# Half of the hidden products read their low parts first, and VectorE, GpSimd do their side work at other places

## The chip, the cores and the metric

One core of a Trainium2 chip runs one program. The metric is the device time of that program in microseconds, the median of several runs; lower is better.

## The reference

The input is 16 tiles of 512 tokens with 256 features. Every tile goes through a layer norm, and its result `xn` feeds two branches that are added to the input:

```python
xn = _layernorm(x, axis=-1)
x = x + attn(xn) + ffn(xn)

# attn: 16 heads of 16, linear attention
q, k = elu(q) + 1, elu(k) + 1
kv = einsum('bhnd,bhnv->bhdv', k, v); k1 = k.sum(axis=2)
out = einsum(q, kv) / clip(sum(q * k1), 1e-6)
out = layernorm(out @ W_proj.T + b_proj) * gamma + beta + xn
# ffn, widths 256 -> 1024 -> 1024 -> 1024 -> 256
h = silu(xn @ w1.T * s1) * (xn @ w2.T * s2)
h = gelu(h @ h1.T * s1h)
h = gelu(h @ h2.T * s2h)
return h @ w3.T * s3
```

The five feed-forward matrices hold -1, 0 and 1 only, and each has a vector of scales. All is float32.

## The kernel before

**Tiles.** The 16 tiles are done one after the other. Tile 0 has a body of its own (`first_body`, with plain block products); tiles 1 to 15 run `body(t, more)`, 1 to 14 in a hardware loop, the last with `more` false. Each engine has its own program, written out by hand in the order in which it is to run, and the engines meet through counting semaphores. There is no scheduler.

**High and low parts.** For float32 precision each activation is split: ScalarE writes a high part in fp32r (`hi_of_block`, `hi_of_difference`), and VectorE then writes the rest in 16 bits (`lo`). A product needs both: a matmul of fp32r data with fp32r weights, and a matmul of the fp16 low part with the upper halves of the same weights, read as bf16. The profile shows them as f32 and f16 matmuls.

**Products.** The two hidden layers (1024 x 1024) are done by a seven-product block scheme (in place of eight). A layer is four "sets" `s`, done in two pairs: pair 0 (`s` = 0, 1) is the first hidden layer and reads the groups G0, G1 in `operands_a`; pair 1 (`s` = 2, 3) is the second and reads H0 (`operands_b`) and H1 (`operands_a`). `products(t, pair, i, parts)` runs product `i` of both sets of a pair: 16 matmuls with one part, then 16 with the other. `HI_FIRST` is `(0, 1)`, `LO_FIRST` is `(1, 0)`. The order is 1, 5, 6, 7, 2, 3, 4. The block that a product reads is `X_OF`: 1 reads B11, 2 B21, 3 B22, 4 T4, 5 T1, 6 T2, 7 T3, where T1 to T4 are differences of blocks, made by GpSimd for G (`t1` to `t4` there) and by VectorE for H.

**Banks.** The results of a set go through three PSUM banks. A product that begins in a bank waits until the former content is read: product 7 for `add_u`, 4 for `add_w`, 3 for `add_c22`. These sums on VectorE feed the GELUs on ScalarE.

**Weights.** The block weights of all products lie in device memory and are loaded into a ring of seven places. GpSimd issues the loads: `refill(t, turn, g)` waits until the products that read part `g` of the ring are done. `refill(t, 2, 1)` brings the weights of product 2 of pair 1, `refill(t, 2, 2)` those of product 3. Between the refills GpSimd computes the reciprocal roots of the two layer norms: `ln1(t + 1)` and `inverse_root(t, 1, ...)`; the latter waits for VectorE's `ln2_stats(t)`, the statistics of the projected attention output.

**Checks.** The 16 low bits of all weights are tested on the way, in tiles 1 to 14, six pieces a tile. SyncE's `load_piece(t - 1, j)` brings piece `j` into the one buffer `raw_weights` once VectorE's `check_piece(t - 1, j - 1)` has read the piece before; `check_piece(t - 1, j)` waits for its load.

**End of a tile.** After the products TensorE runs the `q_step` and `kv_step` of the next tile around the `out_group`s. `kv_step(t + 1, 2)` and `(t + 1, 3)` wait until VectorE's `z_step` 0 and 1 have read their banks.

The names `LO` and `HI` list the order in which low and high parts are made; from it follow the numbers that waits use.

Of the kernel before, what the change touches and what calls it, by code (L numbers as in the profile page):

```python
# [128 lines left out]
HI_FIRST, LO_FIRST = (0, 1), (1, 0)  # L129
# [19 lines left out]
LO = ("G0B11", "G0T1", "G0T2", "G1B11", "G1T1", "G0T3", "G1T2", "G1T3", "G0B21", "G1B21", "G0B22", "G1B22", "G0T4", "G1T4",  # L149
      "H0B11", "H1B11", "H0T1", "H1T1", "H0T2", "H1T2", "H0B22", "H1B22", "H0T3", "H1T3", "H0B21", "H1B21", "H0T4", "H1T4",  # L150
      "O0C22", "O1C22", "O0C11", "O1C11", "O0C12", "O1C12", "O0C21", "O1C21")
# [27 lines left out]
def block_kernel(nc, H, w_ffn, w_attn, vecs, rows, consts, out):  # L179
# [393 lines left out]
    with block:  # L573
# [163 lines left out]
        def _(pool):  # L737
# [7 lines left out]
            def inverse_root(t, which, var, root):  # L745

                pool.wait_ge(var.sem, var.at(t, 1))
                tt(rstd[which][:], vare[which][:], power[:], ALU.pow).then_inc(root.sem, 1)
                pool.wait_ge(root.sem, root.at(t, 0))
                tt(shift[which][:], mean_neg[which][:], rstd[which][:], ALU.mult).then_inc(root.sem, 1)  # L750
# [76 lines left out]
            def body_of(first):  # L827

                def body(t, more):
# [19 lines left out]
                    if more:  # L849
                        ln1(t + 1)  # L850
                    inverse_root(t, 1, ln2_var, ln2_root)
                    if filling:
                        refill(t, 1, 2)
                        refill(t, 1, 3)
                        refill(t, 2, 0)
                        refill(t, 2, 1)
                        refill(t, 2, 2)
                        refill(t, 2, 3)
# [23 lines left out]
        def _(pe):  # L882
# [98 lines left out]
            def run(first, full):  # L981
# [234 lines left out]
                def body(t, more):  # L1216
# [16 lines left out]
                    products(t, 0, 1, HI_FIRST)  # L1233
                    products(t, 0, 5, HI_FIRST)
                    products(t, 0, 6, HI_FIRST)
# [5 lines left out]
                    products(t, 0, 2, HI_FIRST)  # L1241
                    products(t, 0, 3, HI_FIRST)
                    products(t, 0, 4, HI_FIRST)

                    products(t, 1, 1, HI_FIRST)
                    products(t, 1, 5, HI_FIRST)
                    products(t, 1, 6, HI_FIRST)
                    if more:
                        transposes(t + 1, 0)
                        transposes(t + 1, 1)  # L1250
                    products(t, 1, 7, HI_FIRST)
                    products(t, 1, 2, HI_FIRST)
                    products(t, 1, 3, HI_FIRST)
                    products(t, 1, 4, HI_FIRST)
                    if more:
# [312 lines left out]
        def _(dve):  # L1568
# [353 lines left out]
            def run(first):  # L1922
# [115 lines left out]
                def body(t, more):  # L2038
# [20 lines left out]
                    swap(t, 1)  # L2059
                    if checking and more:  # L2060
                        check_piece(t - 1, 0)
                    lo(t, "G1", "T3", first > 0)
# [14 lines left out]
                    if more:  # L2077
                        ln1_stats(t + 1)
                    ln2_stats(t)
                    lo(t, "H0", "B11", first > 0)  # L2080
                    lo(t, "H1", "B11", first > 0)
                    if checking and more:
                        check_piece(t - 1, 1)
                    add_c12(t, 0)
# [15 lines left out]
                    lo(t, "H1", "B22", first > 0)  # L2100
                    if checking and more:
                        check_piece(t - 1, 2)
                    lo(t, "H0", "T3", first > 0)
# [3 lines left out]
                    t4(t, "H0")  # L2107
                    t4(t, "H1")
                    lo(t, "H0", "B21", first > 0)
                    lo(t, "H1", "B21", first > 0)  # L2110
                    lo(t, "H0", "T4", first > 0)
                    lo(t, "H1", "T4", first > 0)
                    if more:
                        transposed_lo(t + 1, 0)
                        transposed_lo(t + 1, 1)
                    add_w(t, 2)
# [108 lines left out]
```

## Time and profile before

| | |
|---|---|
| median of 3 runs | 1482.95 us (1482.51 to 1483.92) |
| the profiled execution | 1482.51 us, span 1480.4 us |
| TensorE matmul queue busy | 1461.8 us, 99% |
| TensorE weight loads busy | 1269.0 us, 86% |
| VectorE busy | 1189.5 us, 80% |
| ScalarE busy | 926.5 us, 63% |
| GpSimd busy | 359.4 us, 24% |
| data moved by DMA | 287.66 MB, mean 194 GB/s |

The page of the profile gives busy times, which overlap between engines. In a timeline a row is a run of equal instructions: start and length in microseconds, engine (PE is TensorE's matmuls, PEld its weight loads, DVE VectorE, ACT ScalarE, POOL GpSimd, SPq SyncE's queue), line of the kernel, what it writes and reads, the shape and how many. The brackets at the end are idle time of the engine before the row and what ended it. The end of a matmul is modelled, so starts are compared here.

### The profile page before, as it was taken

Reading aid. Unit: us, or ns where it says so; the run is one execution under the profiler, and the core shown is the slowest. Engines: PE = TensorE matmul, PEld = TensorE weight load, DVE = VectorE, ACT = ScalarE, POOL = GpSimd, SP = SyncE. Lnnn points to the kernel's source line nnn. Section 1 sums busy time; section 2 is a strip of 40 time slices with the busy share of each in tenths; the row PEclk is TensorE's granted clock in tenths of the full one; section 3 lists DMA queues with packets and bytes.
Section 4 is the critical chain, followed back from the end, with each engine's and each line's share of the span. In section 5 each row is a group of like instructions: output and inputs, shape, how many; then the busy total and the mean of one; then the engine's idle time right before and its main releaser. Section 6 shows DMA issues by size and latency. Waiting matters only on the chain.

```text
span 1480.4 us, 33333 instructions
## 1 busy us (share of the span) xinstructions
PE 1461.8 (99%) x11020; PEld 1269.0 (86%) x11020; DVE 1189.5 (80%) x2208; ACT 926.5 (63%) x1727; POOL 359.4 (24%) x464
## 2 busy tenths in 40 slices
PE   9999999999999999999999999999999999999997
PEld 5998979979798897988979889798897979979797
DVE  6857978788787887978878788897878978789786
ACT  4555666666566675665756667566675666766564
POOL 2213214132141321303223041320413204132130
PEclk9999999999999999999999999999999999999999
DMA  8797846728366382764818548184481845727363
GB/s 233 234 299 245 292 134 201 242 95 280 110 231 216 118 285 77 243 207 146 273 58 274 181 146 305 36 287 160 165 281 48 290 145 191 252 81 263 134 196 120
DMA packets 89090, 287.66 MB, mean 194 GB/s; under 512 B 9696, under 2 KB 55392, under 8 KB 65760
## 3 DMA queue, kind: packets, MB, share of 16 engines
q0 software_dynamic: 43296, 231.75, 47.4%
q1 hardware_dynamic: 44928, 54.29, 11.1%
q10 hardware_dynamic: 832, 1.18, 0.2%
q8 instruction: 19, 0.31, 0.1%
q14 instruction: 15, 0.12, 0.0%
HBM read 270.42 MB, written 25.17 MB: 200 GB/s over the span
## 4 chain that ended last, share of the span: by engine, by line
PE 68%; DVE 11%; issue 10%; ACT 9%; DVEq 1%; DMA 0%; ACTq 0%; SPq 0%
PE ps L1032 37%; PE ps L1005 8%; PE ps L1003 7%; ACT values_out L1371 4%; PE ps L1067 4%; DVE partial_sums L1752 3%; PE ps L892 2%; PE ps L955 2%; PE ps L944 2%; ACT hidden_out L1348 2%; PE ps L893 2%; PE ps L894 2%; DVE zkv L1637 1%; ACT relu_tmp L1384 1%; DVE projected L1792 1%
## 5 line engine op out<-in xcount | busy, mean ns | idle before, releaser
L1032 PE MATMUL ps<-operands_a,hidden_weights 128*128 128x256 f32 x2520 | 355.6, 283 | 0.0
L1032 PE MATMUL ps<-lo_a_in_bits,hidden_weights 128*128 128x256 f16 x2520 | 327.8, 273 | 0.0
L1032 PEld LDWEIGHTS ps<-operands_a,hidden_weights 128*128 128x128 f32 x2520 | 319.9, 188 | 0.7
L783 POOL DMA_DIRECT2D hidden_weights<-weight_blocks x236 | 127.8, 542 | 566.8 <-PE ps L1032 539.6
L1032 PEld LDWEIGHTS ps<-lo_a_in_bits,hidden_weights 128*128 128x128 bf16 x2520 | 238.2, 98 | 30.4
L1702 DVE SCALAR_TENSOR_TENSOR lo_a_in_bits<-values_a,operands_a 128x512 f16<-128x512 f32 x315 | 214.9, 706 | 37.5 <-ACT operands_a L1343 26.4
L1709 DVE SCALAR_TENSOR_TENSOR lo_out_in_bits<-values_out,hidden_out 128x512 f16<-128x512 f32 x120 | 78.7, 687 | 104.1 <-ACT hidden_out L1348 104.1
L1005 PE MATMUL ps<-xnT,w_ffn 128*128 128x512 f32 x512 | 150.5, 421 | 0.0
L1032 PE MATMUL ps<-operands_b,hidden_weights 128*128 128x256 f32 x840 | 143.0, 292 | 2.3 <-DVE gate_ring L1752 1.9
L1343 ACT ACTIVATE operands_a<-values_a 128x512 fp32r<-128x512 f32 x180 | 111.3, 627 | 38.3 <-POOL values_a L758 17.4
L1297 ACT ACTIVATE gate_ring<-ps,vectors 128x512 f32<-128x512 f32 x128 | 86.0, 683 | 67.1 <-PE ps L1003 47.7
L1032 PE MATMUL ps<-lo_b_in_bits,hidden_weights 128*128 128x256 f16 x840 | 127.2, 274 | 0.0
L758 POOL TENSOR_TENSOR values_a<-values_a 128x512 f32<-128x512 f32 x30 | 38.5, 1284 | 365.4 <-DVE values_a L1693 346.4
L1003 PE MATMUL ps<-xnT_lo_in_bits,w_ffn 128*128 128x512 f16 x512 | 124.6, 381 | 0.0
L1693 DVE SCALAR_TENSOR_TENSOR values_a<-ps,vectors,gate_ring 128x512 f32<-128x512 f32 x128 | 94.0, 744 | 30.0 <-ACT gate_ring L1297 29.9
L1032 PEld LDWEIGHTS ps<-operands_b,hidden_weights 128*128 128x128 f32 x840 | 113.6, 189 | 4.1 <-DVE gate_ring L1752 2.1
L1752 DVE TENSOR_TENSOR partial_sums<-partial_sums,ps 128x512 f32<-128x512 f32 x150 | 102.1, 681 | 15.2 <-PE ps L1032 14.1
L1005 PEld LDWEIGHTS ps<-xnT,w_ffn 128*128 128x128 f32 x512 | 93.1, 189 | 21.1
L1389 ACT ACTIVATE exp_tmp<-zkv 128x256 f32<-128x256 f32 x64 | 26.3, 410 | 120.4 <-DVE q L1631 113.9
L1003 PEld LDWEIGHTS ps<-xnT_lo_in_bits,w_ffn 128*128 128x128 bf16 x512 | 43.8, 98 | 63.5 <-issue 22.0
L1371 ACT ACTIVATE values_b<-partial_sums,vectors 128x256 f32<-128x256 f32 x90 | 40.9, 501 | 79.4 <-DVE partial_sums L1752 79.4
L1032 PEld LDWEIGHTS ps<-lo_b_in_bits,hidden_weights 128*128 128x128 bf16 x840 | 73.8, 98 | 11.4
(165 smaller groups left out, 2842.7 us busy)
## 6 DMA issues: line engine op xcount, KB each, us to landing
hidden_weights<-weight_blocks POOLq DMA_DIRECT2D x180, 1024.0 KB, 5.3
hidden_weights<-weight_blocks POOLq DMA_DIRECT2D x60, 512.0 KB, 5.3
raw_weights<-weight_blocks SPq DMA_DIRECT2D x70, 231.5 KB, 4.4
hidden_weights<-in_w_ffn POOLq DMA_DIRECT2D x16, 512.0 KB, 8.4
weight_blocks<-weight_sums SPq DMA_DIRECT2D x16, 512.0 KB, 4.1
weight_blocks<-in_w_ffn SPq DMA_DIRECT2D x16, 512.0 KB, 10.8
out_dram<-acc SPq DMA_DIRECT2D x31, 256.0 KB, 2.2
x<-in_H SPq DMA_DIRECT2D x15, 512.0 KB, 6.6
```

Source lines behind the costliest of these rows:

```text
L783: pool.dma_start(of_ring(ring, g), part_weights((turn + 1) % SETS, g)).then_inc(ring_loaded[g].sem, 16)
L1003: r = mm(gate_bank(o, j), high_halves(wk), xnT_short[:, k, :], start=begins, stop=ends)
L1005: r = mm(gate_bank(o, j), wk, as_used(xnT[:, k, part, :]), start=begins, stop=ends)
L1032: r = mm(bank[:, m * HT:(m + 1) * HT], wk, xk, start=i in firsts and begins and m == 0 and j == 0, stop=i in lasts and ends and m == 1 and ...
L1067: r = mm(bank[:, m * HT:(m + 1) * HT], wk, parts[part][:, j, :], start=n < 4 and g == 0 and part == order[0] and m == 0 and j == 0, stop=n ...
L1297: nc.scalar.activation(gate[:, n % 2, :], gate_bank(o, 0), ACT.Silu, scale=vec[:, V_GATE + o:V_GATE + o + 1]).then_inc(silu_made.sem, 1)
L1343: nc.scalar.activation(hi_part(group, block), value(group, block), ACT.Copy, scale=LIFT).then_inc(hi.sem, 1)
L1371: r = nc.scalar.activation(dst, src[:, m * HT:(m + 1) * HT], ACT.Gelu, scale=vec[:, col:col + 1])
L1693: v.scalar_tensor_tensor(out=ha_values[:, o % HK, first:first + 2, 1, :], in0=two(gate_bank(o, 1)), scalar=vec[:, V_UP + o:V_UP + o + 1], ...
L1702: v.scalar_tensor_tensor(out=part, in0=value(group, block), scalar=LIFT, in1=hi_part(group, block).bitcast(F32), op0=ALU.mult, op1=ALU.sub ...
L1709: v.scalar_tensor_tensor(out=part, in0=hg_values[p][:, :, O_SLOT[c], 1, :], scalar=LIFT, in1=hg[p][:, :, O_SLOT[c], 0, :].bitcast(F32), op ...
L1752: v.tensor_tensor(partial(s, dst), partial(s, kept), product_bank(s, i), ALU.add).then_inc(add.sem, 1)
```

## The change

The order of six of the fourteen products is turned to low part first. In the list `LO` and on VectorE the low parts of H T4 are made ahead of those of H B21. VectorE's `ln2_stats` moves from behind `ln1_stats` to behind the low parts of H B22, and the first three checks of a tile move to later places, the third between the two `transposed_lo`. On GpSimd `inverse_root` of the second layer norm moves behind three refills.

```diff
 LO = (...
-      ... "H0T3", "H1T3", "H0B21", "H1B21", "H0T4", "H1T4",
+      ... "H0T3", "H1T3", "H0T4", "H1T4", "H0B21", "H1B21",
@@ GpSimd
                     if more:
                         ln1(t + 1)
-                    inverse_root(t, 1, ln2_var, ln2_root)
                     if filling:
                         refill(t, 1, 2)
                         refill(t, 1, 3)
                         refill(t, 2, 0)
+                    inverse_root(t, 1, ln2_var, ln2_root)
+                    if filling:
                         refill(t, 2, 1)
                         refill(t, 2, 2)
@@ TensorE
                     products(t, 0, 1, HI_FIRST)
-                    products(t, 0, 5, HI_FIRST)
+                    products(t, 0, 5, LO_FIRST)
                     products(t, 0, 6, HI_FIRST)
...
-                    products(t, 0, 3, HI_FIRST)
+                    products(t, 0, 3, LO_FIRST)
                     products(t, 0, 4, HI_FIRST)
-                    products(t, 1, 1, HI_FIRST)
+                    products(t, 1, 1, LO_FIRST)
                     products(t, 1, 5, HI_FIRST)
-                    products(t, 1, 6, HI_FIRST)
+                    products(t, 1, 6, LO_FIRST)
...
                     products(t, 1, 7, HI_FIRST)
-                    products(t, 1, 2, HI_FIRST)
+                    products(t, 1, 2, LO_FIRST)
                     products(t, 1, 3, HI_FIRST)
-                    products(t, 1, 4, HI_FIRST)
+                    products(t, 1, 4, LO_FIRST)
@@ VectorE
                     swap(t, 1)
-                    if checking and more:
-                        check_piece(t - 1, 0)
                     lo(t, "G1", "T3", first > 0)
...
                         ln1_stats(t + 1)
-                    ln2_stats(t)
                     lo(t, "H0", "B11", first > 0)
                     lo(t, "H1", "B11", first > 0)
                     if checking and more:
-                        check_piece(t - 1, 1)
+                        check_piece(t - 1, 0)
                     add_c12(t, 0)
...
                     lo(t, "H0", "B22", first > 0)
                     lo(t, "H1", "B22", first > 0)
-                    if checking and more:
-                        check_piece(t - 1, 2)
+                    ln2_stats(t)
                     lo(t, "H0", "T3", first > 0)
                     lo(t, "H1", "T3", first > 0)
                     add_u(t, 2)
                     add_u(t, 3)
                     t4(t, "H0")
                     t4(t, "H1")
+                    if checking and more:
+                        check_piece(t - 1, 1)
+                    lo(t, "H0", "T4", first > 0)
+                    lo(t, "H1", "T4", first > 0)
                     lo(t, "H0", "B21", first > 0)
                     lo(t, "H1", "B21", first > 0)
-                    lo(t, "H0", "T4", first > 0)
-                    lo(t, "H1", "T4", first > 0)
                     if more:
                         transposed_lo(t + 1, 0)
+                    if checking and more:
+                        check_piece(t - 1, 2)
+                    if more:
                         transposed_lo(t + 1, 1)
```

## Rows read from the trace of the kernel before

**Rows 1.** Stretches, eighth tile: busy PE, PEld, DVE, ACT, POOL; clock, DMA share, GB/s.

```profile
663.67:754.60 90.93, 90.41 (x685) 78.69 (x684) 74.68 (x140) 58.35 (x110) 22.58 (x29) 1.00 0.56 189
```

**Rows 2.** The chain that ended last, 720 to 757: start, us, what.

```profile
726.46 0.36 DVE xnT L1619
...
728.85 0.69 DVE partial_sums L1752
```

**Rows 3.** The waits: engine and line, releaser, us in total, times, longest.

```profile
PEld ps L892 <- DVE zkv L1637: 16.7, 27, 0.8
```

**Rows 4.** Timeline of TensorE in tile 0: set 2, then set 3.

```profile
75.53 0.72 PE L1067 MATMUL ps<-operands_b,hidden_weights 128*128 128x256 f32 x4
...
77.37 0.72 PE L1067 MATMUL ps<-operands_b,hidden_weights 128*128 128x256 f32 x4
...
95.59 0.72 PE L1067 MATMUL ps<-operands_b,hidden_weights 128*128 128x256 f32 x4
...
99.24 0.72 PE L1067 MATMUL ps<-operands_b,hidden_weights 128*128 128x256 f32 x4
```

**Rows 5.** TensorE's timeline: product 5 of pair 0; 7, 2, 3 of pair 1.

```profile
685.31 2.14 PE L1032 MATMUL ps<-operands_a,hidden_weights 128*128 128x256 f32 x16
...
722.83 0.72 PE L1032 MATMUL ps<-operands_b,hidden_weights 128*128 128x256 f32 x4
...
726.49 0.73 PE L1032 MATMUL ps<-operands_b,hidden_weights 128*128 128x256 f32 x4
...
730.15 0.73 PE L1032 MATMUL ps<-operands_b,hidden_weights 128*128 128x256 f32 x4
```

**Rows 6.** Timeline of VectorE, 684 to 733.

```profile
684.40 2.33 DVE L1702 SCALAR_TENSOR_TENSOR lo_a_in_bits<-values_a,operands_a 128x512 f16<-128x512 f32 x3
...
703.37 1.28 DVE L1778 TENSOR_TENSOR projected<-ps,row_vectors 128x512 f32<-128x512 f32 x2
...
706.65 0.68 DVE L1702 SCALAR_TENSOR_TENSOR lo_b_in_bits<-values_b,operands_b 128x512 f16<-128x512 f32 x1
...
718.74 0.63 DVE L1841 SCALAR_TENSOR_TENSOR low_bits<-raw_weights,low_bits 128x463 uint32<-128x463 uint32 x1
719.29 0.68 DVE L1702 SCALAR_TENSOR_TENSOR lo_b_in_bits<-values_b,operands_b 128x512 f16<-128x512 f32 x1
...
721.37 0.69 DVE L1752 TENSOR_TENSOR partial_sums<-partial_sums,ps 128x512 f32<-128x512 f32 x1 [0.79 <-PE ps L1032]
...
722.85 0.68 DVE L1727 TENSOR_TENSOR values_b<-values_b 128x512 f32<-128x512 f32 x1
```

**Rows 7.** Timeline of ScalarE: the high part of H0 B11.

```profile
705.51 0.62 ACT L1330 ACTIVATE operands_b<-values_b 128x512 fp32r<-128x512 f32 x1
```

**Rows 8.** Timeline of GpSimd: `refill` (1, 2) and (2, 1).

```profile
708.87 0.61 POOL L783 DMA_DIRECT2D hidden_weights<-weight_blocks  x1 [0.33 <-issue]
...
718.38 0.53 POOL L783 DMA_DIRECT2D hidden_weights<-weight_blocks  x1 [3.25 <-PE ps L1032]
```

**Rows 9.** DMA issues in 708.5:709, then 367.2:367.8: KB, us to landing.

```profile
hidden_weights<-weight_blocks POOLq DMA_DIRECT2D x1, 1024.0 KB, 5.3
raw_weights<-weight_blocks SPq DMA_DIRECT2D x1, 231.5 KB, 2.6
...
hidden_weights<-weight_blocks POOLq DMA_DIRECT2D x1, 1024.0 KB, 7.3
raw_weights<-weight_blocks SPq DMA_DIRECT2D x1, 231.5 KB, 7.0
```

**Rows 10.** SyncE's timeline and DMA issues, 719 to 720: piece 3.

```profile
719.56 0.33 SPq L601 DMA_DIRECT2D raw_weights<-weight_blocks  x1
...
raw_weights<-weight_blocks SPq DMA_DIRECT2D x1, 231.5 KB, 4.5
```

**Rows 11.** The table of stretches: DMA at 696 and 722, last number GB/s.

```profile
696.00:698.00 2.00, 2.00 (x20) 1.86 (x19) 2.00 (x4) 0.76 (x1) 0.53 (x1) 1.00 1.14 456
...
722.00:724.00 2.00, 2.00 (x20) 2.00 (x19) 1.82 (x4) 0.44 (x1) 0.45 (x1) 1.00 1.04 348
```

More of the change, by code:

```diff
@@ L149 @@
 LO = ("G0B11", "G0T1", "G0T2", "G1B11", "G1T1", "G0T3", "G1T2", "G1T3", "G0B21", "G1B21", "G0B22", "G1B22", "G0T4", "G1T4",
-      "H0B11", "H1B11", "H0T1", "H1T1", "H0T2", "H1T2", "H0B22", "H1B22", "H0T3", "H1T3", "H0B21", "H1B21", "H0T4", "H1T4",
+      "H0B11", "H1B11", "H0T1", "H1T1", "H0T2", "H1T2", "H0B22", "H1B22", "H0T3", "H1T3", "H0T4", "H1T4", "H0B21", "H1B21",
       "O0C22", "O1C22", "O0C11", "O1C11", "O0C12", "O1C12", "O0C21", "O1C21")
```

## The prediction, made blind

> **What bounds the kernel now.** The page first: TensorE's matmul queue is busy for 99% of the span (the table above). Nothing that is hidden under it can save time; what counts is whether a moved piece of work makes TensorE wait. The table of stretches then gives the period: the eighth tile takes 90.93 us, 90.41 of it with a matmul running [rows 1]. Third the chain that ended last, over this tile: from 726.46 to 753.11 it does not run through TensorE at all. It goes from `transposed_lo` over `add_c22` on VectorE, the GELUs and a table load on ScalarE, `ln2_gain_and_shift` and `z_step` on VectorE, into the last `kv_step` on TensorE (two of its links: [rows 2]). So VectorE has no slack in this stretch, although it is busy for 74.68 us of 90.93 only [rows 1]. The waits say the same: the weight loads of `kv_step` wait for `z_step` 27 times, 16.7 us in all [rows 3]. Last I laid the timelines of VectorE, TensorE and GpSimd beside the program order of `body`, instruction by instruction, for the tile that starts at 663.67.
>
> **Part 1, half of the products run low part first.** A product pair is 32 matmuls, 16 high (f32) and 16 low (f16). What a change of type costs can be read in tile 0. Set 2 runs high, low, high, low, 8 at a time: 1.84 us for one product (77.37 - 75.53). Set 3 already alternates the order, so that equal types meet: 3.65 us for two (99.24 - 95.59) [rows 4]. 2 x 1.835 - 3.65 = 0.02 us for each round high-low-high saved. The body runs 14 pairs, 14 rounds; after the change 8. Gain 6 x 0.02 = 0.12 us a tile, 15 tiles: -1.8 us. Bounds: nothing, and 0.04 a round (-3.6), the spread of the two-digit starts.
> A low-first product needs its low parts 16 matmuls (1.9 us) earlier. Product 5 of pair 0 starts at 685.31 [rows 5]; the low part that it reads latest, G1 T1, is the first of the three in the row at 684.40, thus ready at about 685.1 to 685.5 [rows 6], and is read four matmuls later, at 685.7: no wait, at most 0.2 us. The others have microseconds, all but product 2 of pair 1, below.
>
> **Part 2, VectorE's order.** All pieces keep their cost; their places change.
> (a) The `check_piece` and `ln2_stats` (703.37 to 706.65, 3.28 us [rows 6]) ahead of the H blocks go. This buys little: the next thing, the low part of H0 B11, waits for ScalarE's high part, which ends at 705.51 + 0.62 = 706.13 [rows 7]. So it starts at 706.16 instead of 706.65: 0.49 us early.
> (b) This lead lasts to the low parts of H B22, which ended a `check_piece` before 719.29, at 718.74; now at 718.25. There `ln2_stats` now stands instead of a 0.55 us check. So H T3's low part starts at 718.20 + 3.28 = 721.5 instead of 719.29, and the two `add_u` at 722.7 and 723.3, the first instead of 721.37 [rows 6]. The old 0.79 us of idle before them is spent.
> (c) Product 7 of pair 1 writes the bank that the first `add_u` reads. It began at 722.83 [rows 5]; now 723.37 + 0.05 = 723.4. TensorE waits 0.6 us.
> (d) `t4` twice 723.9, then `check_piece` 1 (0.55) 725.1 to 725.7, low T4 twice, low B21 twice, ending at 728.1. Product 2 now wants low B21 first; with the wait of (c) it would be due at 727.1. TensorE is 1 us late here for VectorE alone.
> (e) `transposed_lo` 0 at 728.0, `check_piece` 2 at 728.6 at the earliest. By VectorE's own work `add_c22` is late by 1.04 (at `t4`: 723.89 - 722.85) + 2 x 0.55 = 2.14 us.
>
> **Part 3, GpSimd.** `inverse_root` of ln2 moves from ahead of three ring loads to behind them, because its input is late. Behind it now stands `refill(t, 2, 1)`, issued at 718.38 [rows 8]. Before, VectorE's next instruction after `ln2_stats` began at 706.65 [rows 6], and the next ring load went out at 708.87 [rows 8]: 2.2 us for the root. New: VectorE's next begins at 721.5, so the load goes out at 723.7, 5.3 us late, and `refill(t, 2, 2)` is queued behind it (about 724.4). A 1 MB ring load lands in 5.3 us, and in 7.3 under traffic [rows 9]. Product 2 of pair 1 reads it: from 726.49 to 729.0 (or 731.0). TensorE is 2.5 to 4.5 us late, of which I take the lower end, since it goes out ahead of the other; this comes in place of the waits of (c) and (d), not on top.
>
> **Part 4, the raw pieces.** One buffer: SyncE loads piece 2 only when `check_piece` 1 has read piece 1. Before, the checks were spread over the tile. Now check 1 ends at 725.7 and check 2 is due at 728.6. The load is issued 0.2 later, 725.9 (719.56 [rows 10] after a check that ended at 719.37 [rows 6]). Alone it lands in 2.6 us [rows 9]; with a ring load issued 1.2 us ahead it took 4.5 [rows 8, 10], with one issued just ahead 7.0, where the ring load took 7.3 [rows 9]: it lands with what was issued before it. Here two delayed ring loads of 1 MB are ahead. 2.34 MB at some 400 GB/s (stretches show 348 and 456 [rows 11]) are 5.8 us, behind the 2.0 us that the lone piece shows beyond its bytes (2.6 - 0.24 MB / 400): 723.7 + 7.8 = 731.5. VectorE stands before check 2 from 728.6 to 731.5. Then 0.55 (check), 0.60 (`transposed_lo` 1), 0.60 twice (`add_w`), 0.60 + 0.08: the first `add_c22` ends at 731.5 + 3.05 = 734.55 instead of 728.85 + 0.68 = 729.53 [rows 2], 5.0 us late. Product 3, which writes its bank, slips from 730.15 [rows 5] to 734.6, and by the chain of the second view the 5.0 us reach the end of the tile, since every link behind it is back to back.
> The Trainium skill (DMA: Bandwidth & Descriptors, "Anatomy of one DMA — SWDGE (gpsimd) path" and "Queues, rings and completion order") fits a transfer as 2.0 us plus its bytes at 436 GB/s and lets each DMA engine take turns between queues; by it the piece, 2.5 us alone as in the trace, would land at about 728.5 and cost nothing. The 7.0 us row speaks against it.
>
> **Sum**, against the profiled execution's 1482.51 us (span 1480.4; the median shown is 1482.95): tiles 1 to 14 with 5.0 us each, 70; the last tile has no such checks, only the ring load and the stall of (c), 2.3; type changes -1.8. 1482.5 + 70.5 = 1553. Its own range: the piece in 4.5 us gives (730.4 + 3.05) - 729.53 = 3.9 a tile, 1538; landing at 733.0 gives 6.5 a tile, 1574.
>
> **Rivals.**
> Ring load only: the raw piece gets its share at once and lands by 728.6. Then a tile is late by the larger of VectorE's 2.14 and TensorE's 2.5 to 4.5 less the 0.6 us of waits for `z_step` (16.7 / 27) that it swallows: 2.1 to 3.9. 15 x 2.5 - 1.8 = +36: 1518. For it: the load alone takes 2.6 us. Against it: both rows with a ring load ahead. The two rules of the skill's page named above lead here.
> Deeper: two transfers ahead and the next ring loads behind slow each other as in the 7.3 us row, piece 2 lands after 733.0, piece 3 makes VectorE wait too: over 6.5 a tile, 1574 to 1600.
> Partly: VectorE's and GpSimd's lateness is met by idle that I have not seen; only (c)'s 0.6 us stays: 15 x 0.6 - 1.8 = +7, 1490.
> Hidden: VectorE's moves are all covered, the type changes give 1.8 us: 1481. For it: TensorE shows almost no wait in the products now. It needs `add_u` to end by 722.8.
> Faster: `add_c22` comes early instead of late. Then the waits for `z_step` vanish, up to 16.7 us [rows 3], taken as 0.6 a tile or 10 us, plus 1.8: 1471. This decides if `ln2_stats` in its new place costs less than the 0.49 + 0.55 + 0.79 = 1.8 us that are free ahead of `add_u`; it takes 3.28.
>
> **Chances.** Forecast 0.55, ring load only 0.20, deeper 0.08, partly 0.04, hidden 0.08, faster 0.05. Slower by over 0.2% (3 us, about what a measurement of this kernel can tell from no change): 0.87; within 0.2%: 0.08; faster: 0.05. The range takes in the ring-only case from 1508 and the forecast up to its bound, 1574.
>
> **What the profile after should show.** Period about 96 us; `check_piece` with an idle gap of 2 to 3 us before it, ended by the load of raw weights; matmuls of the hidden products waiting for the ring load, and for `add_u` and `add_c22` (0.6 us and more a tile); GpSimd's power waiting long for VectorE; the piece's issue to landing at 5 us and more; the high-low rounds down to 8 a tile; matmul time itself unchanged. TensorE's granted clock, 1.00 now [rows 1], should stay: no wait is over 3 us. I am wrong if the second check finds its piece landed, or if the ring load is not what product 2 waits for.

## The result, and the profile after

The changed kernel takes 1590.95 us (median of 4 runs, 1588.35 to 1591.22); the kernel before took 1483.26 us beside it (4 runs, 1482.51 to 1483.92). The ratio is 1.0723, with a 95% interval of 1.0703 to 1.0741: 107.7 us slower. The forecast was 1553, its range ended at 1574. The time is that of the rival "deeper".

The profiled execution took 1589.78 us, with a span of 1587.6 us against 1480.4. By the starts of the tiles in TensorE's timeline, the 14 tiles in the loop (1 to 14) hold 108.0 us of the difference, 7.71 us each in the mean: tile 1 starts at 117.98 before and 117.41 after, tile 15 at 1391.10 and 1498.49. The last tile costs nothing (89.3 us before, 89.1 after). As in the prediction the eighth tile is read; it is tile 7, as the first is tile 0. It starts at 709.12 (663.67 before), so "62.24 into the tile" is 771.36 here. Its time, then two short stretches in it, by the table of stretches (columns as in [rows 1]):

```profile
709.12:807.94 98.82, 92.82 (x685) 80.86 (x684) 74.41 (x140) 58.40 (x111) 23.10 (x29) 0.97 0.51 174
782.00:786.00 4.00, 3.80 (x17) 3.66 (x18) 2.02 (x5) 3.90 (x10) 0.40 (x1) 0.50 0.74 245
786.00:790.00 4.00, 4.00 (x31) 3.32 (x30) 3.17 (x6) 2.86 (x7) 0.53 (x1) 0.80 0.21 78
```

The tile is 7.89 us longer than [rows 1]. VectorE's, ScalarE's and GpSimd's busy times are the same to half a microsecond: no work was added, it is all waiting. TensorE's went from 90.41 to 92.82, and its granted clock from 1.00 to 0.97; the second row shows where: for some microseconds it ran at 0.50. The waits of the whole run (engine and line, releaser, us in total, times, longest):

```profile
DVE low_bits L1842 <- DMA raw_weights<-weight_blocks: 99.9, 27, 4.8
POOL rstd L748 <- DVE minus_mean L1587: 99.3, 15, 6.7
PE ps L1033 <- DVE partial_sums L1753: 55.9, 29, 3.6
PE ps L1033 <- DMA hidden_weights<-weight_blocks: 24.1, 15, 1.9
PEld ps L893 <- DVE zkv L1638: 8.2, 15, 0.8
```

The first four lines are the waits that the prediction had named. In the kernel before GpSimd waited for `ln2_stats` for 3.4 us in all, and the other three were not there. All lines of the code have moved down by one. VectorE waits for a raw piece 27 times: for piece 2 in all 14 tiles, and for piece 3 in all of them but the eighth. So the eighth tile shows the wait for piece 2 by itself, and the other tiles have one more. The weight loads of `kv_step` wait for `z_step` 8.2 us, in [rows 3] it was 16.7.

The chain that ended last, from 768.7 to 782.2 (start, us, what), holds most of the story. Read it down:

```profile
768.76 0.68 DVE gate_ring L1753
769.44 0.60 DVE values_b L1728
770.04 0.60 DVE values_a L1728
770.64 0.56 DVE low_bits L1842
...
771.36 7.59 DMA raw_weights<-weight_blocks
...
779.60 0.67 DVE xnT L1620
780.28 0.60 DVE partial_sums L1753
...
781.39 0.69 DVE partial_sums L1753
782.08 0.12 issue
782.20 7.91 PE ps L1033 x46
```

The late `add_u` (`gate_ring`), `t4` twice, check 1, then a load of piece 2 that takes 7.59 us, then the second `transposed_lo`, `add_w`, `add_c22` (781.39) and product 3. TensorE is in it only again at 782.20. VectorE's timeline shows the gap; columns as in [rows 6]:

```profile
763.71 1.27 DVE L1779 TENSOR_TENSOR projected<-ps,row_vectors 128x512 f32<-128x512 f32 x2
...
766.96 0.68 DVE L1703 SCALAR_TENSOR_TENSOR lo_b_in_bits<-values_b,operands_b 128x512 f16<-128x512 f32 x1
...
773.52 0.68 DVE L1620 SCALAR_TENSOR_TENSOR xnT<-ps,xnT 128x512 fp32r<-128x512 f32 x1
779.04 0.64 DVE L1842 SCALAR_TENSOR_TENSOR low_bits<-raw_weights,low_bits 128x463 uint32<-128x463 uint32 x1 [4.84 <-DMA raw_weights<-weight_blocks]
...
781.39 0.68 DVE L1753 TENSOR_TENSOR partial_sums<-partial_sums,ps 128x512 f32<-128x512 f32 x1
```

GpSimd's timeline shows what is ahead of the piece on the DMA engines, and, at 772.59 and 773.62, what comes behind it (columns as in [rows 8]):

```profile
767.13 1.40 POOL L748 TENSOR_TENSOR rstd<-var_plus_eps,power 128x4 f32<-128x4 f32 x1 [6.67 <-DVE minus_mean L1587]
...
769.31 1.15 POOL L783 DMA_DIRECT2D hidden_weights<-weight_blocks  x2 [0.50 <-issue]
772.59 0.53 POOL L783 DMA_DIRECT2D hidden_weights<-weight_blocks  x1 [2.13 <-PE ps L1033]
773.62 0.53 POOL L783 DMA_DIRECT2D hidden_weights<-weight_blocks  x1 [0.50 <-issue]
```

DMA issues in 769.3:769.7 (`refill(t, 2, 1)`), then 771:771.6 (piece 2); KB, us to landing, as in [rows 9] and [rows 10]:

```profile
hidden_weights<-weight_blocks POOLq DMA_DIRECT2D x1, 1024.0 KB, 5.3
...
raw_weights<-weight_blocks SPq DMA_DIRECT2D x1, 231.5 KB, 7.6
```

TensorE's timeline, products 7, 2 and 3 of pair 1, which answer to the last three of [rows 5]:

```profile
768.97 0.74 PE L1033 MATMUL ps<-operands_b,hidden_weights 128*128 128x256 f32 x4 [0.50 <-DVE partial_sums L1753]
...
774.82 0.61 PE L1033 MATMUL ps<-lo_b_in_bits,hidden_weights 128*128 128x256 f16 x4 [1.93 <-DMA hidden_weights<-weight_blocks]
...
782.20 1.22 PE L1033 MATMUL ps<-operands_b,hidden_weights 128*128 128x256 f32 x4 [3.57 <-DVE partial_sums L1753]
783.21 1.05 PE L1033 MATMUL ps<-operands_a,hidden_weights 128*128 128x256 f32 x4
784.07 1.05 PE L1033 MATMUL ps<-operands_b,hidden_weights 128*128 128x256 f32 x4
```

Product 7 starts 0.69 later in its tile than before (59.85 against 59.16), product 2 2.88 later (65.70 against 62.82), product 3 6.60 later (73.08 against 66.48). Product 3 then starts at half clock: its groups of four come 0.86 us apart, where those of product 2 come 0.44 to 0.56 apart. The fall came after TensorE had idled for 1.93 and then for 3.57 us; in [rows 1] the clock was 1.00. The Trainium skill (TensorE: Matmul & The Clock Gate, "Wait — 56ns, not 53.3ns?") gives start-to-start at the low level as the columns divided by 1.2 GHz; that makes an estimate of 213 ns for 256 columns. The trace agrees with 215 ns ((784.07 - 783.21) / 4).

### The profile page after: what moved, and what is told of

It is laid out like the page before. It is cut to its first block, busy times and chain, and to the rows that moved or that the text cites. A ratio compares the mean times of both kernels' runs of the same rounds, so it can differ in the third digit from the quotient of the medians.

```text
span 1587.6 us, 33333 instructions
## 1 busy us (share of the span) xinstructions
PE 1494.1 (94%) x11020; PEld 1294.5 (82%) x11020; DVE 1183.8 (75%) x2208; ACT 926.1 (58%) x1727; POOL 366.9 (23%) x464
## 4 chain that ended last, share of the span: by engine, by line
PE 57%; DVE 14%; issue 10%; ACT 9%; DMA 8%; DVEq 1%; ACTq 0%; SPq 0%
PE ps L1033 22%; DMA raw_weights<-weight_blocks 8%; PE ps L1006 7%; PE ps L1004 7%; PE ps L1120 4%; PE ps L1068 3%; PE ps L893 3%; DVE partial_sums L1753 3%; PE ps L894 3%; PE ps L895 3%; ACT values_a L1372 3%; PE ps L956 2%; PE ps L945 2%; DVE values_b L1728 2%; ACT values_out L1372 1%
## 5 line engine op out<-in xcount | busy, mean ns | idle before, releaser
L1033 PEld LDWEIGHTS ps<-operands_a,hidden_weights 128*128 128x128 f32 x2520 | 328.0, 194 | 0.3
L1033 PEld LDWEIGHTS ps<-lo_a_in_bits,hidden_weights 128*128 128x128 bf16 x2520 | 242.9, 99 | 32.2 <-DVE lo_a_in_bits L1703 0.2
L1033 PE MATMUL ps<-operands_b,hidden_weights 128*128 128x256 f32 x840 | 152.0, 306 | 56.8 <-DVE partial_sums L1753 55.9
L1033 PEld LDWEIGHTS ps<-operands_b,hidden_weights 128*128 128x128 f32 x840 | 122.9, 203 | 63.9 <-issue 61.2
L1033 PE MATMUL ps<-lo_b_in_bits,hidden_weights 128*128 128x256 f16 x840 | 133.8, 284 | 24.1 <-DMA hidden_weights<-weight_blocks 24.1
L1344 ACT ACTIVATE operands_a<-values_a 128x512 fp32r<-128x512 f32 x180 | 111.4, 627 | 38.2 <-POOL values_a L758 17.7
L1372 ACT ACTIVATE values_out<-partial_sums,vectors 128x256 f32<-128x256 f32 x90 | 40.9, 502 | 149.7 <-DVE partial_sums L1753 149.7
L1842 DVE SCALAR_TENSOR_TENSOR low_bits<-raw_weights,low_bits 128x463 uint32<-128x463 uint32 x84 | 53.3, 634 | 99.9 <-DMA raw_weights<-weight_blocks 99.9
L1033 PEld LDWEIGHTS ps<-lo_b_in_bits,hidden_weights 128*128 128x128 bf16 x840 | 80.9, 103 | 41.5 <-DVE lo_a_in_bits L1703 21.1
L1703 DVE SCALAR_TENSOR_TENSOR lo_b_in_bits<-values_b,operands_b 128x512 f16<-128x512 f32 x105 | 71.9, 684 | 42.7 <-ACT operands_b L1331 42.6
## 6 DMA issues: line engine op xcount, KB each, us to landing
raw_weights<-weight_blocks SPq DMA_DIRECT2D x70, 231.5 KB, 2.7
```

The lines of the kernel that those rows point to most:

```text
L1033: r = mm(bank[:, m * HT:(m + 1) * HT], wk, xk, start=i in firsts and begins and m == 0 and j == 0, stop=i in lasts and ends and m == 1 and ...
L1344: nc.scalar.activation(hi_part(group, block), value(group, block), ACT.Copy, scale=LIFT).then_inc(hi.sem, 1)
L1372: r = nc.scalar.activation(dst, src[:, m * HT:(m + 1) * HT], ACT.Gelu, scale=vec[:, col:col + 1])
L1703: v.scalar_tensor_tensor(out=part, in0=value(group, block), scalar=LIFT, in1=hi_part(group, block).bitcast(F32), op0=ALU.mult, op1=ALU.sub ...
```

## The experiments

The first column of numbers is the median, the second the ratio with its 95% interval. The "eighth tile" is its period by the table of stretches (90.93 in [rows 1]); "`add_c22` late" is how much later in the tile the first `add_c22` starts than before (65.18 into the tile).

| kernel | us | ratio | eighth tile | `add_c22` late |
|---|---|---|---|---|
| changed kernel | 1590.95 | 1.0723 (1.0703 to 1.0741) | 98.82 | 7.09 |
| e1, low-first products alone | 1481.41 | 0.9993 (0.9984 to 1.0002) | 90.89 | |
| e4, the checks alone | 1498.82 | 1.0111 (1.0094 to 1.0128) | 92.05 | 1.13 |
| e5, statistics and root alone | 1504.58 | 1.0149 (1.0132 to 1.0166) | 92.53 | 1.65 |
| e6, changed, root behind two loads | 1512.92 | 1.0203 (1.0186 to 1.0220) | 93.06 | 2.16 |
| e7, changed, two checks at old places | 1520.68 | 1.0256 (1.0239 to 1.0273) | 93.73 | 1.79 |
| e9, changed, next ring loads held | 1559.87 | 1.0519 (1.0501 to 1.0536) | 96.79 | 5.59 |
| e8, changed, filler matmuls | 1587.27 | 1.0706 (1.0689 to 1.0722) | 97.59 | 6.67 |
| e10, filler, check 3 late | 1581.55 | 1.0667 (1.0649 to 1.0684) | 98.21 | 6.74 |
| e11, check 3 late | 1590.52 | 1.0724 (1.0706 to 1.0742) | 98.94 | 6.68 |
| e2, sums first | 1467.10 | 0.9894 (0.9879 to 0.9909) | 89.76 | -1.20 |
| e3, sums first and low-first | 1464.95 | 0.9878 (0.9863 to 0.9893) | | |

The kernel before took 1482.54, 1482.63 or 1482.67 us beside them. The eighth tile is only one: in the mean of tiles 1 to 14 a tile takes 98.65 us in the changed kernel, 98.38 in e8, 98.02 in e10, 98.75 in e11 and 96.49 in e9 (90.94 before). The eighth tile of e8 is its shortest.

### Which part does it

**e1** turns the six products and nothing else.

```diff
-                    products(t, 0, 5, HI_FIRST)
+                    products(t, 0, 5, LO_FIRST)
...
-                    products(t, 1, 2, HI_FIRST)
+                    products(t, 1, 2, LO_FIRST)
```

> The kernel before with only the six products turned to low part first. Theory A: six high-low rounds a tile fewer at 0.02 us, nothing waits: -1.8 us, 1481 us, hardly above the noise. Theory D (low parts come too late somewhere): slower than before by 3 us or more.

Measured: -1.1 us, an interval that holds 1. The turned products are worth nothing that this measurement can tell, and cost nothing that it can tell. No run takes them alone out of the changed kernel.

**e4** moves the checks alone in the kernel before, **e5** `ln2_stats` and `inverse_root` alone.

```diff
 e4
-                    if checking and more:
-                        check_piece(t - 1, 0)
...
                     if checking and more:
-                        check_piece(t - 1, 1)
+                        check_piece(t - 1, 0)
...
-                    if checking and more:
-                        check_piece(t - 1, 2)
                     lo(t, "H0", "T3", first > 0)
...
                     t4(t, "H1")
+                    if checking and more:
+                        check_piece(t - 1, 1)
...
                         transposed_lo(t + 1, 0)
+                    if checking and more:
+                        check_piece(t - 1, 2)
```

> The kernel before with only the three checks moved to their new places; products, statistics and the root as before. Theory A (the change is slow because late ring loads, late checks and the wait for the raw piece build on one another): alone the checks cost little. VectorE gets two checks (1.1 us) ahead of add_c22 instead of behind idle time, the raw piece meets no late ring load and lands in 2.6 to 4.5 us; 1.1 to 1.6 us a tile, total 1498 to 1507 us. Theory B (a raw piece asked for right behind a check always costs a full landing): the wait stays 5 us or more a tile, total over 1550.

```diff
 e5
-                    inverse_root(t, 1, ln2_var, ln2_root)
                     if filling:
...
                         refill(t, 2, 0)
+                    inverse_root(t, 1, ln2_var, ln2_root)
+                    if filling:
                         refill(t, 2, 1)
...
-                    ln2_stats(t)
...
                     lo(t, "H1", "B22", first > 0)
+                    ln2_stats(t)
```

> The kernel before with only ln2_stats and inverse_root moved. Theory A: GpSimd issues the ring load for product 2 about 5 us late, the product waits 2.3 us; no wait for a raw piece, because the checks stand far apart. 1.7 to 2.5 us a tile, total 1507 to 1521 us. Theory B: this part is nearly harmless, under 1495, and the checks carry the loss.

Measured: +16.2 us and +22.0 us. In both, the period grows by what `add_c22` is late: 1.12 by 1.13, 1.60 by 1.65. In e4 that is two checks of 0.55; piece 2 is not waited for, since the ring loads ahead of it are on time. VectorE does wait for piece 3 in 13 tiles of e4, up to 2.2 us, but the sum behind it is no later than `add_c22`, so this wait is hidden. In e5 `inverse_root` holds the ring loads and product 2 waits 1.23 us for one, but piece 2 has been checked ahead of them, as in the kernel before. e5 came out just under its expected stretch, as product 2 was expected to wait 2.3 us. Together the parts cost 38.2 us, the change 107.7: some 70 us come only when both are there.

### Cutting the link from either side

**e6** is the changed kernel with `inverse_root` behind `refill(t, 2, 2)`, so the ring loads are on time; **e7** the changed kernel with checks 0 and 1 at their old places, so that piece 2 is requested early.

```diff
 e6
-                    inverse_root(t, 1, ln2_var, ln2_root)
-                    if filling:
                         refill(t, 2, 1)
                         refill(t, 2, 2)
+                    inverse_root(t, 1, ln2_var, ln2_root)
+                    if filling:
                         refill(t, 2, 3)
```

> The changed kernel with inverse_root moved two ring loads further down, so that both 1 MB loads go out on time; checks and statistics stay at their new places. Theory A: nothing is ahead of raw piece 2 any more, it lands in 2.6 to 4.5 us, VectorE waits 0 to 2 us; the tile is late by VectorE's own 2.1 us (up to 4): total 1510 to 1540, granted clock at 1.00. Theory B: the piece still costs a full landing of 7 us: total over 1570.

```diff
 e7
                     swap(t, 1)
+                    if checking and more:
+                        check_piece(t - 1, 0)
...
                     if checking and more:
-                        check_piece(t - 1, 0)
+                        check_piece(t - 1, 1)
...
                     t4(t, "H1")
-                    if checking and more:
-                        check_piece(t - 1, 1)
```

> The changed kernel with checks 0 and 1 moved up (to the old places of 0 and 1), so that raw piece 2 has 16 us to land; ln2_stats, inverse_root, the late ring loads and check 2 between the two transposed_lo stay. Theory A: the wait before the check vanishes; what is left is the late ring load, 2 to 3 us a tile: total 1510 to 1525. Theory C (the two late ring loads alone cost most): total over 1550.

Measured: +30.3 us and +38.1 us, both far below 107.7. In e6 the piece that took 7.6 us lands in 2.6 (DMA issue at 739.12; the two ring loads in the row are issued at 735.0, 4.1 us ahead of it, and at 740.4, 1.2 us behind it), and check 2 follows without a gap in VectorE's timeline:

```profile
hidden_weights<-weight_blocks POOLq DMA_DIRECT2D x2, 1024.0 KB, 5.2
raw_weights<-weight_blocks SPq DMA_DIRECT2D x1, 231.5 KB, 2.6
```

```profile
741.89 0.63 DVE L1842 SCALAR_TENSOR_TENSOR low_bits<-raw_weights,low_bits 128x463 uint32<-128x463 uint32 x1
...
744.23 0.68 DVE L1753 TENSOR_TENSOR partial_sums<-partial_sums,ps 128x512 f32<-128x512 f32 x1
```

e6 is thus VectorE's own lateness alone, and measures that term of the prediction: `add_c22` 2.16 late, the period 2.13 longer, 30.3 us over 14 tiles. Its waits for piece 3 (19.0 us in all) are hidden, but for 0.8 us in tile 1. e7 holds the ring load's term, and one more. Its waits:

```profile
DVE low_bits L1842 <- DMA raw_weights<-weight_blocks: 40.0, 13, 4.2
...
PE ps L1033 <- DMA hidden_weights<-weight_blocks: 24.7, 15, 1.8
```

Product 2 waits for its ring load as in the changed kernel, and starts 2.67 late (746.29 in a tile from 680.80). Check 2 does not wait. Check 3 does, in 13 tiles: its piece was issued at 746.25 with a ring load 0.96 ahead, and took 6.3 us. The period grows by 2.80, as much as VectorE's first sum behind check 3 is late (73.60 into the tile against 70.82).

So both links are needed: late ring loads, and a late request for the piece that then shares with them. This is the forecast's mechanism against the rivals "ring load only" and "partly".

### Why 7.6 us and not 5.6

The forecast's sum for the piece had two ring loads ahead of it and nothing behind. But `refill(t, 2, 3)` goes out 1.2 us behind the piece. **e9** makes GpSimd wait for piece 2 to land ahead of that refill, everything else as in the changed kernel.

```diff
                         refill(t, 2, 2)
+                        if more:
+                            pool.wait_ge(piece_loaded[2].sem, piece_loaded[2].at(t - 1, 0))
                         refill(t, 2, 3)
```

> The changed kernel, but GpSimd's refill (2, 3) and those behind it wait until raw piece 2 has landed. Theory F (transfers issued after the piece share the DMA engines with it, which the forecast left out): piece 2 lands 5.6 to 6.1 us after its issue instead of 7.3, add_c22 ends 1.2 to 1.7 us earlier. The held loads then stand ahead of piece 3, so the wait for piece 3 grows; total between 1568 and 1590. Theory G (only what is issued ahead of the piece counts): piece 2 still takes 7.3 us.

Measured: 1559.87 us, 31.1 less than the changed kernel and below the expected stretch. Piece 2 lands in 6.1 us in the eighth tile and in 5.8 to 5.9 in the other thirteen, where the changed kernel shows 7.2 to 7.6 in tiles 1 to 13. The wait for piece 3 did not grow as expected, but became shorter: the waits for both pieces fall from 99.9 to 70.6 us. TensorE's wait for the sums falls to 2.4 us at the longest. Waits of e9:

```profile
DVE low_bits L1844 <- DMA raw_weights<-weight_blocks: 70.6, 27, 3.3
PE ps L1035 <- DVE partial_sums L1755: 40.0, 29, 2.4
```

So the earlier piece 2 is not all of the 31.1 us. In the mean of the 14 tiles `add_c22` is 5.36 late in e9 and 6.72 in the changed kernel; 14 times the difference is 19 us. The rest, some 12 us, is what lies behind `add_c22`, the subject of the next section.

The changed kernel holds a trial of its own: in tile 14 the next ring loads go out 3.9 us behind the piece in place of 1.2, and the piece takes 6.0. Loads issued 1.2 and 2.3 us behind the piece, on a different queue, thus make it land 1.3 to 1.5 us later here. In e6 there are such loads too, but none just ahead, and the piece took 2.6 us: in these runs loads behind it cost something only where loads ahead had held it up. The Trainium skill (DMA: Bandwidth & Descriptors, "Queues, rings and completion order") says that each DMA engine takes turns between the queues packet by packet. By that rule loads behind the piece can slow it, and the trace agrees. The prediction's rival "ring load only" also took from it that a small load gets its share at once and passes the large ones ahead of it. With that the trace does not agree: 231.5 KB took 2.6 us in e6 and 7.6 in the changed kernel. The fit that the prediction takes from the Trainium skill (DMA: Bandwidth & Descriptors, "Anatomy of one DMA — SWDGE (gpsimd) path") is stated there for loads issued by GpSimd, while SyncE issues the piece; its estimate of 2.5 us is close to the 2.6 of e6 all the same.

### The clock, and piece 3

Two things were left that the forecast did not have: half clock in product 3, and a second wait of VectorE, for piece 3. **e8** is the changed kernel with 24 matmuls in TensorE's idle time ahead of product 3. **e11** moves check 3 of the changed kernel behind the low part of O0 C12, and **e10** does both.

```diff
 e8, e10
+                def filler(t):
+                    pe.wait_ge(xnT_split.sem, xnT_split.at(t, 0))
+                    for i in range(24):
+                        mm(att_bank(A_Q0)[:, 0:HT], wqkv[:, 0, 0, 0:P], xnT[:, 0, 0, 0:HT], start=True, stop=True)
...
                     products(t, 1, 2, LO_FIRST)
+                    if more:
+                        filler(t + 1)
                     products(t, 1, 3, HI_FIRST)
```

```diff
 e10, e11
-                    if checking and more:
-                        check_piece(t - 1, 3)
...
                     lo_of_output(t, 1, "C12", first > 0)
+                    if checking and more:
+                        check_piece(t - 1, 3)
```

> The changed kernel with 24 extra matmuls of 256 columns (2.8 us, their result is overwritten unused) between products 2 and 3 of pair 1, where TensorE stands still waiting for add_c22. If the fall of the granted clock costs time, the extra work saves some: product 3 takes 3.7 us instead of 6.2, and the tile, bound by VectorE's late chain, gets 0.8 us shorter: 1580 us, granted clock near 1.00. If the clock is without consequence, no change (1588 to 1593) or slower.

> The changed kernel with the 24 filler matmuls and with check 3 moved behind the low parts of output C12, so that neither the clock nor the wait for raw piece 3 can delay the chain. Theory H (either of the two alone is hidden under the other): the tile is bound by piece 2's 6.7 us alone, period 97.6 us in every tile: 1575 us.

> The changed kernel with only check 3 moved behind the low parts of output C12. Theory H: the wait for piece 3 is gone but the granted clock still falls during product 3, which costs the chain up to 0.8 us: 1580 to 1588 us. If the clock has no part, as with the filler: 1575.

Measured: the filler alone gives 3.7 us, and the intervals of e8 and the changed kernel overlap; the late check alone gives 0.4, which is nothing that can be told; both together give 9.4. None of the three expectations held: e8 was to take 1580 or at least 1588 and took 1587.27, e11 was to take 1580 to 1588 and took 1590.52, e10 was to take 1575 and took 1581.55. In e8 the clock stays 1.00 through product 3 (table of stretches, then TensorE's timeline with the filler):

```profile
781.00:785.00 4.00, 3.29 (x28) 3.12 (x29) 2.34 (x4) 3.38 (x9) 0.53 (x1) 1.00 0.73 243
```

```profile
777.99 3.00 PE L1050 MATMUL ps<-xnT,wqkv_parts 128*128 128x256 f32 x24
...
781.71 0.73 PE L1033 MATMUL ps<-operands_b,hidden_weights 128*128 128x256 f32 x4 [0.73 <-DVE partial_sums L1760]
```

The clock fell in all 14 tiles of the changed kernel and in none of e8, so the idle time before product 3 was what lowered it. What the half clock costs once check 3 is out of the way is e11 against e10: 9.0 us, 0.64 a tile. In the changed kernel it lies beside the wait for piece 3, and where only one of the two is taken away, the other still delays VectorE's next sums: in e8, without the half clock, the period still grows 0.90 more than `add_c22` is late (mean of 14 tiles), against 0.99 in the changed kernel.

In the eighth tile, where piece 3 lands in time, the half clock is seen alone: the first sums of the next two pairs behind `add_c22` stand 7.80 and 7.88 late, `add_c22` itself 7.09; in e8 all three are 6.66 to 6.67 late. The chain that ended last, from `add_c22` on, shows who then sets the end of the tile, first in the changed kernel, then in e8:

```profile
781.39 0.69 DVE partial_sums L1753
...
782.20 10.02 PE ps L1033 x64
...
801.56 3.75 PE ps L1120 x32
```

```profile
780.90 0.69 DVE partial_sums L1760
...
782.83 0.57 ACT values_out L1379 x2
```

In the changed kernel the chain stays on TensorE from product 3 to the end of the eighth tile, and so it does in tiles 6 to 11 and 14; in the others, as in e8, it goes over ScalarE and VectorE, in five of them through the load of piece 3. The eighth tile adds up by TensorE: product 3 starts 6.60 late, takes 6.21 in place of 3.66, and 1.25 of waiting behind it, about the waits for `z_step`, are gone: 6.60 + 2.55 - 1.25 = 7.90, against 7.89.

e10 missed its 1575 by 6.5 us, half a microsecond a tile. In its eighth tile the check at its new place stands just ahead of a sum, which starts at 82.30 into the tile against 81.67 in e8: the check's own 0.55 us came onto the path. That accounts for the miss: in the mean of the 14 tiles this sum is 7.11 later than before, `add_c22` 6.56, and the period 7.09 longer, so the wait of check 4 for its piece (2.84 us in the eighth tile), which comes behind the sum, adds nothing. e11 has that check on the path too, and keeps the half clock; it is as slow as the changed kernel.

### A version that is faster than both

If the tile's end follows `add_c22` late, it should follow it early. **e2** puts the two `transposed_lo`, which only the next tile reads, behind `add_w` and `add_c22` in the kernel before; **e3** adds the low-first products.

```diff
-                    if more:
-                        transposed_lo(t + 1, 0)
-                        transposed_lo(t + 1, 1)
                     add_w(t, 2)
                     add_w(t, 3)
                     add_c22(t, 2)
                     add_c22(t, 3)
                     if more:
+                        transposed_lo(t + 1, 0)
+                        transposed_lo(t + 1, 1)
                         cut_lo(t + 1)
```

> The kernel before with the two transposed_lo of VectorE moved behind the four sums add_w and add_c22 (ahead of cut_lo), so that add_c22 ends 1.2 us earlier. If the chain from add_c22 over the GELUs, the table load and ln2_gain_and_shift to z_step is what delays kv_step, its waits of 0.6 us a tile go: -9 us, 1474 us. If kv_step waits for something else, no change (1481 to 1485).

> Both edits above together: the six products low part first and the sums ahead of transposed_lo. Separate causes, so they add: -11 us, 1472 us.

Measured: 1467.10 and 1464.95 us, 1.1% and 1.2% faster than before; e3 is the fastest kernel of the study. In e2 `add_c22` is 1.20 us early and the period 1.17 shorter. The eighth tile of e2, and its wait for `z_step`:

```profile
656.09:745.85 89.76, 89.76 (x686) 78.79 (x685) 74.94 (x140) 58.37 (x111) 22.61 (x29) 1.00 0.55 191
```

```profile
PEld ps L892 <- DVE zkv L1637: 0.6, 4, 0.2
```

A matmul runs in 89.76 of 89.76 us, and 0.6 us is left of the 16.7 of [rows 3]. The gain of e2 is 15.4 us, about that whole wait and more than the 9 expected. It also says that this wait is worth 16.7 / 14 = 1.2 us a tile (two waits in a tile, 0.6 each), not the 0.6 of the prediction.

## Why the prediction was too small

**Right: the reading of what bounds the kernel.** VectorE's chain from `transposed_lo` over `add_c22` to `z_step` sets the tile's end. In e2, e4, e5 and e6 the period changes by what `add_c22` moves, to within 0.05 us, in the eighth tile and in the mean of the 14. In the changed kernel this holds up to `add_c22`; behind it TensorE's product 3 at half clock takes over in half of the tiles.

**Right, as far as can be told: part 1 is near nothing.** Forecast -1.8 us with bounds 0 and -3.6; e1 gave -1.1, which is not told apart from none. Its period is 0.04 us shorter, where 0.12 was expected.

**Right: VectorE's places (part 2, a to e).** In the tile, `add_u` at 59.0 and 59.6 (forecast 59.0 and 59.6), product 7 at 59.85 (59.7), check 1 at 61.4 (61.4). Of the term of 2.14 us for VectorE's own work, e6 shows 2.16.

**Right: GpSimd's ring load (part 3).** Forecast: issued 60.0 into the tile, landing in 5.3, product 2 at least 2.5 late. Measured: 60.19, 5.3 and 2.88.

**Right: the link between the two (part 4).** VectorE waits for piece 2 behind the late ring loads; neither of the prediction's two signs of being wrong appeared, and e6 and e7 cut the link from either side.

**Wrong: the size of the landing of piece 2 (part 4).** The request is where it was put, at 62.24 (62.2). The landing was worked out as 5.6 us, with nothing behind the piece. It took 7.6 in the eighth tile and 7.2 to 7.5 in tiles 1 to 13 otherwise, because what is queued behind shares too; e9 held the next loads back and the piece was at 5.8 to 6.1. `add_c22` was therefore 7.09 late in the eighth tile and 6.72 in the mean, not 5.0: 24 us over 14 tiles. The forecast's own range allowed a landing at 733.0 in its time frame; it came at 663.67 + 62.24 + 7.59 = 733.5. This was the rival "deeper", which had been given 0.08. Its evidence was at hand: the row of 7.0 us [rows 9] was used to show that a small piece lands with what was issued before it, but its size was not carried over.

**Wrong: nothing was put behind `add_c22` for the clock or for piece 3.** "Its granted clock should stay: no wait is over 3 us" had no row for that reason. TensorE waited 3.57 us, and the clock fell to 0.50 once in every tile from 1 to 14; in e9 and in tile 14 it fell where the longest wait was 2.3 us. VectorE's wait for piece 3, in all the tiles but the eighth, had no term either. Together the two put 0.99 us a tile on top of what `add_c22` is late (0.80 in the eighth tile, for the clock alone): 14 us. The rival "deeper" had named piece 3, not the clock.

**Wrong, and small:** the waits for `z_step` were taken as 0.6 us a tile; they are 1.2. They bound what a late TensorE can hide and what an early `add_c22` can give: e2 gained 15.4 us where the rival "faster" had 10 for these waits. The 2.3 us for the last tile did not appear, 89.3 us before and 89.1 after: the kernel before already waited there for `add_u`, 1.90 us at 1452.75 by TensorE's timeline. The 3.05 us added behind the landing are 3.03 by their own terms, and the 1508 at the lower end of the range has no working; neither bears on the result.

The sum with the measured terms, means of tiles 1 to 14: 14 x (6.72 + 0.99) + 0 = 108, against 107.7 measured. The turned products are inside these terms. Against the forecast's 70.5 that is 24 us more for the landing of piece 2 and 14 for what lies behind `add_c22`.

## What to carry to other kernels

When a request is moved to just behind a late large transfer, count the bytes ahead of it and also those that will be queued before it lands; a row of a small load under traffic is a better price than its bytes over a bandwidth. Two delays that each cost little alone (here 16 and 22 us) can chain into one that costs 108, so undo each of them by itself: a change whose parts don't add up has a link between them. And where a chain of one engine sets the end, look for work in it that nobody needs yet: moving 1.2 us of it back gave 1.1%, which the change under study did not touch.

## What the runs showed of the hardware

- A 231.5 KB load took 2.6 us with no ring load issued less than 4 us ahead of it and one 1.2 us behind (e6), 5.8 to 6.1 with two 1 MB loads 2.2 and 1.6 us ahead (e9), and 7.2 to 7.6 with the same two ahead and further loads 1.2 and 2.3 us behind. In the changed kernel it landed about 1.5 us after the second load ahead of it, in e9 0.3 us after it.
- The granted clock fell to 0.50 in a stretch that followed idle times of 1.93 and 3.57 us (the changed kernel's eighth tile; it fell in all 14). In e9 idle times of 1.4 to 1.7 and about 2.3 us stand in every tile, and it fell in 8 of the 14. It stayed 1.00 in all 14 tiles with 1.6 to 1.8 us alone (e7), and with 1.4 to 1.6 us, a filler and 0.7 us (e8). Product 3 took 5.0 to 6.6 us where the clock fell in the changed kernel, and 3.7 at full clock.
- Of about 2.5 us more for a product at half clock, only 0.64 a tile reached the time (e11 against e10): in e10 the chain that ended last goes over ScalarE and VectorE and leaves TensorE slack for the rest, in e11 it goes through product 3.
